# The front of a gated-linear-attention block by pairs of tiles: gates in halves, values between transposes, queries ahead of decays

**Profiler page.** How to read it: one execution, slowest core, us unless ns; L and a number is a source line. 1 busy time by engine, 2 the same in 40 slices (tenths; PEclk the granted TensorE clock), 3 DMA queues, 4 the chain that set the end, 5 groups by cost and what they waited for, 6 DMA issues and landing times.

```text
span 111.3 us, 2359 instructions
## 1 busy us (share of the span) xinstructions
PE 104.7 (94%) x807; PEld 78.9 (71%) x807; DVE 80.1 (72%) x277; ACT 65.0 (58%) x128; POOL 41.8 (38%) x77
## 2 busy tenths in 40 slices
PE   6999899999999999999999999999999999999940
PEld 6967379676567677864458676557679999999930
DVE  2988919997594949664579776496898475656881
ACT  4754678873384695939963272345477756555350
POOL 6676300005031243332149956044246463030570
PEclk9999999999999999999999999999999999999999
DMA  2975620001211000000000000000000000303015
GB/s 59 276 180 163 170 69 0 0 10 43 51 26 24 3 0 6 0 0 0 6 0 3 0 3 0 6 0 0 0 0 0 0 0 6 94 0 94 0 36 155
DMA packets 7660, 4.12 MB, mean 37 GB/s; under 512 B 1889, under 2 KB 7201, under 8 KB 7649
## 3 DMA queue, kind: packets, MB, share of 16 engines
q1 hardware_dynamic: 6896, 3.77, 12.7%
q10 hardware_dynamic: 752, 0.21, 0.8%
HBM read 2.54 MB, written 1.05 MB: 32 GB/s over the span
## 4 chain that ended last, share of the span: by engine, by line
PE 73%; DVE 12%; POOL 5%; ACT 4%; issue 3%; POOLq 1%; DVEq 0%; ACTq 0%
PE banks L603 10%; PE banks L642 10%; PE banks L568 9%; PE banks L576 5%; PE banks L497 4%; PE banks L419 4%; PE banks L435 4%; PE banks L628 3%; PE banks L630 3%; POOL x_rs L317 3%; PE banks L445 3%; PE banks L474 3%; PE banks L527 2%; DVE att L1060 2%; DVE xh L1008 2%
## 5 line engine op out<-in xcount | busy, mean ns | idle before, releaser
L897 ACT ACTIVATE hid<-banks,b_col,alpha 128x512 f32<-128x512 f32 x16 | 12.2, 776 | 7.6 <-PE banks L630 7.6
L327 POOL TENSOR_SCALAR_AFFINE_SELECT att<-att 128x256 f32<-128x256 f32 x16 | 5.9, 407 | 25.0 <-ACT att L817 25.0
L642 PEld LDWEIGHTS banks<-bin2T,hid 128*128 128x128 f32 x96 | 12.4, 191 | 0.9
L642 PE MATMUL banks<-bin2T,hid 128*128 128x128 f32 x96 | 12.6, 275 | 0.0
L603 PEld LDWEIGHTS banks<-w_down,act_T 128*128 128x128 f32 x64 | 8.2, 191 | 4.1 <-issue 3.2
L380 POOL TENSOR_TENSOR ln_rs<-ln_ve,minus_half 128x1 f32<-128x1 f32 (+1 forms) x7 | 5.3, 754 | 11.9 <-DVE ln_ve L1261 11.8
L862 ACT ACTIVATE gate_s<-banks 128x512 f32<-128x512 f32 x8 | 4.7, 596 | 8.6 <-PE banks L568 8.6
L1198 DVE TENSOR_TENSOR act_T<-banks,gate_s 128x512 f32<-128x512 f32 x8 | 5.4, 689 | 5.9 <-PE banks L576 3.4
L376 POOL TENSOR_TENSOR k_up<-qk,b_row 128x128 f32<-128x128 f32 x16 | 7.0, 467 | 5.4 <-DVE qk L1233 5.4
L603 PE MATMUL banks<-w_down,act_T 128*128 128x128 f32 x64 | 8.6, 278 | 0.0
L568 PE MATMUL banks<-nT,w_gu 128*128 128x512 f32 x16 | 8.2, 593 | 0.0
(11 more groups left out here) (157 smaller groups left out, 256.3 us busy)
## 6 DMA issues: line engine op xcount, KB each, us to landing
xs<-_attn_hidden_states_dram SPq DMA_DIRECT2D x8, 128.0 KB, 3.1
out_dram<-xh SPq DMA_DIRECT2D x3, 256.0 KB, 2.3
w_in<-in_L_ffn_w_dram SPq DMA_DIRECT2D x2, 256.0 KB, 3.6
k_up<-qk SPq DMA_DIRECT2D x12, 32.0 KB, 2.0
out_dram<-xh SPq DMA_DIRECT2D x3, 64.0 KB, 2.2
gu_in<-in_L_attn_W_gate_dram SPq DMA_DIRECT2D x1, 176.0 KB, 3.2
gu_in<-in_L_attn_W_up_dram SPq DMA_DIRECT2D x1, 176.0 KB, 3.1
w_down<-in_L_attn_W_down_dram SPq DMA_DIRECT2D x2, 64.0 KB, 2.5
```

What stands on the lines that cost most here:

```text
L327: ins = pool.affine_select(out=part, in_=part, compare_op=ALU.is_ge, fill=0.0, base=0, pattern=[[0, TB], [1, P]], channel_multiplier=-1)
L642: ins = pe.matmul(ffn_ps(c, t), hid[:, n % 4, cols(t)], bin2T[:, j, :], start=(j == 0 and t == 0), stop=(j == NF - 1), skip_group_check=True)
L897: act.activation(hid[:, n % 4, :], hid_ps[n % 3], ACT.Gelu, bias=b1_col[:, j:j + 1], scale=alpha1[:, j:j + 1]).then_inc(S["hid_ok"], 1)
```

**Timings so far.**

| what | value |
|---|---|
| time, median of 3 runs | 113.04 us |
| time of the profiled execution | 113.05 us |
| its span | 111.3 us |
| TensorE busy | 104.7 us (94%) |
| VectorE busy | 80.1 us (72%) |
| ScalarE busy | 65.0 us (58%) |
| GpSimd busy | 41.8 us (38%) |
| chain that ended last, by engine | TensorE 73%, VectorE 12%, GpSimd 5%, ScalarE 4%, issue 3% |

**Task.**

```python
x = hidden_states
h = _rms(x, attn_norm_w)
q, k, v = (h @ Wq, h @ Wk, h @ Wv)
glog = jax.nn.log_sigmoid(h @ Wgk1 @ Wgk2 + bgk2) / GATE_LOGIT_NORMALIZER
o = _gla_chunk(q, k, v, glog, NUM_HEADS)   # chunks of 64, b = cumsum(glog), qe = q * exp(b) ...
g_out = (h @ Wg).reshape(o.shape)
o = _rms(o, gnorm_w) * (g_out * jax.nn.sigmoid(g_out))
attn_out = o.reshape(x.shape[0], x.shape[1], -1) @ Wo
x2 = attn_out + x
...
x = _layernorm(x + _L0_attn_ref(...), axis=-1)
x = _layernorm(x + _L0_ffn_ref(...), axis=-1)
```

**Patch.** Six things change. Chunk 0's transposes go to two banks, one for each pair of tiles, each pair is copied out by itself, and chunk 0's gate matmul runs in two halves. The squares and the root of chunk 1 go by pairs, and chunk 2's squares are split around chunk 1's scaling. The first half of `project_vz(1)` runs between the transposes of chunks 2 and 3, and `project_g(1)` one place earlier. `project_qk(0)` runs ahead of `decay(0)`. GpSimd's two memsets wait until the query and key weights are scaled. The gate weights have a semaphore of their own and are scaled ahead of x's last tile on ScalarE; two `keep_busy` matmuls around chunk 0's transposes go, and the decay weights' product goes ahead of these transposes.

```diff
-        def xT_ps(c):
-            return bank(c % 2)
+        def xT_ps(c, t=0):
+            return bank(3 if c == 0 and t >= TB else c % 2)
...
-        x_parts = [(0, TB), (TB, TC)] + [(c * TC, (c + 1) * TC) for c in range(1, NC)]
+        x_parts = [(i, i + TB) for i in range(0, 2 * TC, TB)] + [(c * TC, (c + 1) * TC) for c in range(2, NC)]
...  GpSimd
                 pool.tensor_tensor(x_rs[:, i:e], x_ve[:, i:e], minus_half[:, 0:e - i], ALU.pow)\
                     .then_inc(S["xrs_ok"], 1)
+            pool.wait_ge(S["w_qk_ok"], 1)
             pool.memset(w_down[:, 2:4, :], 0.0).then_inc(S["down_zero"], 1)
             pool.memset(act_mix[:, :, :], 0.0).then_inc(S["mix_zero"], 1)
...  TensorE
-                    ins = pe.transpose(xT_ps(c)[:, cols(t)], xh[:, c * TC + t, :], ident[:, :])
+                    ins = pe.transpose(xT_ps(c, t)[:, cols(t)], xh[:, c * TC + t, :], ident[:, :])
+                    if c == 0 and t == TB - 1:
+                        ins.then_inc(S["xT_pe"], 1)
                 ins.then_inc(S["xT_pe"], 1)
...
             def project_g(c):
                 if c == 0:
                     pe.wait_ge(S["w_g_ok"], 1)
-                pe.wait_ge(S["xT_ok"], c + 1)
+                    pe.wait_ge(S["xT_ok"], 1)
+                    pe.matmul(g_ps(c)[:, halves(0)], w_g[:, :], xT[:, c, halves(0)], start=True, stop=True)
+                    pe.wait_ge(S["xT_ok"], 2)
+                    pe.matmul(g_ps(c)[:, halves(1)], w_g[:, :], xT[:, c, halves(1)], start=True, stop=True)\
+                        .then_inc(S["g_pe"], 1)
+                    return
+                pe.wait_ge(S["xT_ok"], c + 2)
...
-            def project_vz(c):
+            def project_vz(c, a=0, z=TC):
...
-                for t in range(TC):
+                for t in range(a, z):
                     ins = pe.matmul(vz_ps(c)[:, t // TB, t % TB, :], xT[:, c, cols(t)], w_vz[:, :],
                                     start=True, stop=True)
-                ins.then_inc(S["vz_pe"], 1)
+                if z == TC:
+                    ins.then_inc(S["vz_pe"], 1)
...
-            keep_busy(3)
-            turn_x(0)
+            keep_busy(2)
             pe.wait_ge(S["gk1T_ok"], 1)
             pe.wait_ge(gk2_w_in, 16)
             pe.matmul(bank(6)[:, 0:DK], gk1T[:, :], gk2_in[:, :], start=True, stop=True).then_inc(S["gkw_ps"], 1)
-            keep_busy(1)
+            turn_x(0)
             project_g(0)
             turn_x(1)
             project_vz(0)
+            project_g(1)
             turn_x(2)
-            project_g(1)
+            project_vz(1, 0, TB)
             turn_x(3)
             project_g(2)
             project_g(3)
-            project_vz(1)
+            project_vz(1, TB, TC)
             project_vz(2)
             project_vz(3)
+            project_qk(0)
             decay(0)
-            project_qk(0)
             decay(1)
             project_qk(1)
...  ScalarE
+            def copy_xT0(a):
+                act.wait_ge(S["xT_pe"], a + 1)
+                act.activation(xT[:, 0, halves(a)], xT_ps(0, a * TB)[:, halves(a)], ACT.Copy).then_inc(S["xT_ok"], 1)
...
-            scale_x()
             act.wait_ge(anw_in, 16)
-            act.wait_ge(vg_w_in, 32)
+            act.wait_ge(g_w_in, 16)
             act.activation(w_g[:, :], w_in[:, 2 * DK + DV:2 * DK + 2 * DV], ACT.Copy, scale=anw[:, 0:1])\
                 .then_inc(S["w_g_ok"], 1)
-            copy_xT(0)
+            scale_x()
+            copy_xT0(0)
+            copy_xT0(1)
+            act.wait_ge(v_w_in, 16)
             act.activation(w_vz[:, 0:DV], w_in[:, 2 * DK:2 * DK + DV], ACT.Copy, scale=anw[:, 0:1])\
                 .then_inc(S["w_v_ok"], 1)
             silu_g(0)
             copy_xT(1)
+            silu_g(1)
             copy_xT(2)
-            silu_g(1)
             copy_xT(3)
...  VectorE
-                if c == 0 or z == TC:
+                if c <= 1 or z == TC:
                     ins.then_inc(S["xve_ok"], 1)
...
             squares_x(1, TB, TC)
-            squares_x(2, 0, TC)
-            scale_x(1, 0, TC)
+            squares_x(2, 0, TB)
+            scale_x(1, 0, TB)
+            scale_x(1, TB, TC)
             dve.wait_ge(anw_in, 16)
             dve.wait_ge(S["gkw_ps"], 1)
             dve.tensor_scalar(w_vz[:, DV:VZ], bank(6)[:, 0:DK], anw[:, 0:1], None, ALU.mult).then_inc(S["w_z_ok"], 1)
+            squares_x(2, TB, TC)
             squares_x(3, 0, TC)
             scale_x(2, 0, TC)
             scale_x(3, 0, TC)
```

More of the change, by code:

```diff
@@ L191, in gla_block_and_binary_ffn @@
         x_in = [sem(f"x_in{b}") for b in range(NB)]
-        anw_in, attn_w_in, vg_w_in, gk1_w_in, gk2_w_in = sem("anw_in"), sem("attn_w_in"), sem("vg_w_in"), sem("gk1_w_in"), sem("gk2_w_in")
+        anw_in, attn_w_in, gk1_w_in, gk2_w_in = sem("anw_in"), sem("attn_w_in"), sem("gk1_w_in"), sem("gk2_w_in")
+        g_w_in, v_w_in = sem("g_w_in"), sem("v_w_in")
         z_bias_in, wo_w_in, mlp_w_in = sem("z_bias_in"), sem("wo_w_in"), sem("mlp_w_in")
@@ L390, in turn_x @@
             def turn_x(c):
-                pe.wait_ge(S["xh_dve"], c + (1 if c == 0 else 2))
+                pe.wait_ge(S["xh_dve"], (1, 4, 5, 6)[c])
                 if c >= 2:
-                    pe.wait_ge(S["xT_ok"], c - 1)
+                    pe.wait_ge(S["xT_ok"], c)
                 for t in range(TC):
@@ L427, in decay @@
                     pe.wait_ge(S["dsum_ok"], 1)
-                    pe.wait_ge(S["xT_ok"], NC)
+                    pe.wait_ge(S["xT_ok"], NC + 1)
                 else:
@@ L763, in _ @@
             act.dma_start(gk2_in[:, :], Wgk2).then_inc(gk2_w_in, 16)
-            act.dma_start(w_in[:, 2 * DK + DV:2 * DK + 2 * DV], Wg).then_inc(vg_w_in, 16)
-            act.dma_start(w_in[:, 2 * DK:2 * DK + DV], Wv).then_inc(vg_w_in, 16)
+            act.dma_start(w_in[:, 2 * DK + DV:2 * DK + 2 * DV], Wg).then_inc(g_w_in, 16)
+            act.dma_start(w_in[:, 2 * DK:2 * DK + DV], Wv).then_inc(v_w_in, 16)
             act.wait_ge(S["warm_ok"], 1)
@@ L776, in scale_x @@
                 ins.then_inc(S["xh_act"], 1)
+            def copy_xT0(a):
+                act.wait_ge(S["xT_pe"], a + 1)
+                act.activation(xT[:, 0, halves(a)], xT_ps(0, a * TB)[:, halves(a)], ACT.Copy).then_inc(S["xT_ok"], 1)
             def copy_xT(c):
-                act.wait_ge(S["xT_pe"], c + 1)
+                act.wait_ge(S["xT_pe"], c + 2)
                 act.activation(xT[:, c, :], xT_ps(c), ACT.Copy).then_inc(S["xT_ok"], 1)
@@ L999, in squares_x @@
                                                    ALU.add, x_ve[:, i:i + 1])
-                if c == 0 or z == TC:
+                if c <= 1 or z == TC:
                     ins.then_inc(S["xve_ok"], 1)
             def scale_x(c, a, z):
-                dve.wait_ge(S["xrs_ok"], 1 + a // TB if c == 0 else c + 2)
+                dve.wait_ge(S["xrs_ok"], 2 * c + 1 + a // TB if c <= 1 else c + 3)
                 for t in range(a, z):
```

**Estimate beforehand.** In the first 29 us one chain bounds: x's scaling, the fourth chunk's transposes, then unresting TensorE. Values end 1.0 us earlier, the swap takes most back, leaving 0.36 us: 113.04 - 0.36 = 112.68 us, range 112.2 to 113.1.

**Effect.** About level: a run takes 0.44% less time than it did.

The kernel after the change takes 112.72 us (median of 9 runs, 112.36 to 114.64); before it took 113.05 us (median of 9). The ratio is 0.9956 with a 95% interval of [0.9941, 0.9971], so the change saves 0.0044 x 113.05 = 0.50 us. Some executions took 1 to 3 us more than the fastest of their kernel, 13 of 48 in the five kernels that have the other edits of the change and 3 of 72 in the three that do not, from a cause that no run here settles; the ratio leaves out the two of them that are among the nine above.

The account below looks back on a forecast made before the run.

Parts of the forecast that it names:

- The scaling: VectorE's scaling of x's last chunk, 1.65 us for four tiles: holding both memsets back should remove about 0.78 us.
- The last transposes: Chunk 3's transposes on TensorE, at 12.65 us before: estimated to start at 12.35 us, 0.3 us earlier.
- The filling: Half of chunk 1's values on TensorE, put ahead of the last transposes: 0.67 us less of values behind them.
- The swap: Queries ahead of the first decay: 0.86 us before it, ScalarE's 0.60 us eviction laid bare, leaving 0.36 us gain.
- What follows the front: TensorE and VectorE work started by the queries: nothing there should swallow the gain of 0.36 us.
- The way to a slower kernel: Last transposes do not move, the bare eviction costs more than the filling saves: 0.24 us, 113.3 us; chance of slower 0.14.

**Why the prediction was right in its sum and off in three of its terms.**

The prediction was 112.68 us and a gain of 0.36 us; the median is 112.72 us, and the saving by the compared runs is 0.50 us. The main cause is the one that it put first, with a larger share than it gave it: GpSimd's two memsets, of 0.31 and 0.95 us, no longer stand in the way of VectorE's scaling of the last chunk of x. With the memsets held back in the kernel before and nothing else changed, the time was 112.38 us (0.9933 of before). With everything else changed and the memsets back in place it was 113.17 us (1.0012). Holding back two instructions that have no part in the work around them accounts for all of the saving; what the other edits win and lose beside them sums to nothing or a small loss.

- **The scaling.** The step was that 0.78 us of scaling goes. It ends at 11.77 us instead of 12.60, 0.83 us earlier. The mechanism is now shown as well: with the larger memset made twice as wide it took 0.85 us longer, the two scalings beside it took 852 and 853 ns longer, and the time rose by 0.78 us. The Trainium skill, "SBUF — State Buffer", section "Who interferes with whom", says that VectorE in a two-port mode and GpSimd share a port pair as an exclusive lock, and that the later one fully blocks. The memsets' rows agree: beside them two scalings took 1193 and 1057 ns, the others near 280. No run shows which mode VectorE was in.
- **The last transposes.** For the start of chunk 3's transposes on TensorE the estimate was 12.35 us and the measurement 11.99. The step took TensorE's free time of 12.2 us, added the filling and let the work by pairs of tiles give back half a microsecond. More came back: chunk 1's transposes started at 8.24 us instead of 8.85, and the next gates could be done before chunk 2's transposes. So the values ended 1.36 us earlier instead of 1.0.
- **The filling.** The step credited half of chunk 1's values, moved ahead of the last transposes, with 0.67 us on the path. In the trace the values behind the transposes take 3.40 us instead of 4.04, so the size is right. But the gain holds only beside the swap, the queries put ahead of the first decay: without the filling, swap in place, the kernel took 113.23 us (1.0010). Without both, the trace's last queries of the front, the first 29 us, end at 28.25 us against 28.57 with both. The filling also delays the last transposes, from 11.81 us to 11.99, and with them the first decay logits on VectorE, from 17.12 to 17.25.
- **The swap.** The step said that the queries cost 0.86 us ahead of the first decay, that ScalarE's eviction is laid bare, and that this takes 0.64 of the 1.0 us back. The rows are there: 0.86 us of queries, then an eviction of 0.61 us for which TensorE waits, 0.77 us with handovers, where the step had 0.60 and a short handover. But undoing the swap moved the last queries of the front by only 0.18 us (28.39 against 28.57). Without the swap the first decay waits 0.26 us for its logits, which stand behind the last gates and a table load of 1.28 us in ScalarE's list; behind this wait it takes 1.16 us instead of 0.91; and the next queries wait for VectorE's product, which hardly moves (20.27 against 20.29 us). The step counted TensorE's list alone.
- **What follows the front.** The step said that nothing later swallows the gain. In the traces 0.52 us at the last queries of the front became 0.56 us at the last output's issue. This held.
- **The way to a slower kernel.** It asked for last transposes that do not move, and they moved by 0.66 us. Its price of 0.24 us was also wrong by the prediction's own rows: it charged the queries ahead of the first decay and did not count that they no longer stand behind it. Added up as the main sum was, with 0.64 us for the eviction and its handover, the second decay would have started at 19.16 - 0.67 + 0.86 + 0.89 + 0.64 = 20.88 us, against 20.91 before: no loss.

So the sum came out near the measurement because its errors in part offset each other: the values ended 0.36 us earlier than it had them, and the bare eviction, with the handovers and the decay behind it, cost more than it had. That the median lies 0.04 us from the forecast is in part luck; the saving was 0.14 us larger. One finding weakens the picture and stays open: by the compared times the kernel without filling and swap has a wide interval (0.9962 [0.9923, 1.0001]); that it beats the whole change is read from one trace each.

**What to carry to other kernels.**

When a group of equal instructions takes twice as long in one place, ask for its shortest and longest members: if most keep their time and one or two stand still until another engine's instruction ends, suspect that instruction, and make it longer to test it. Work that only prepares something for later (a memset) belongs into a stretch where the other engine waits anyway, and one line that moves it can be worth as much as a new order of the whole stage. Before a new order is credited with a filled gap, follow the other engines' lists to the point that the gap leads to: here the decay logits set the first decay once the values end early enough, and the filling paid back only a part of what the swap had cost.

**What the runs showed of the hardware.**

A GpSimd instruction beside VectorE does not always block it. In the whole change GpSimd's second root of 128x4 elements ran until 10.86 us (8.88 + 1.98), with four of the eight scalings beside it, and none of the 15 scalings took more than 287 ns. Beside the memsets, the larger of them 128x1024, two took 1193 and 1057 ns; with 128x2048 in its place, 2045 and 1910. The Trainium skill, "SBUF — State Buffer", section "Who interferes with whom", has whichever instruction comes first hold the pair for its whole length. For this root the measurement decides otherwise, as far as GpSimd's durations, which are rough in this profile, can tell. Whether the root touches memory only briefly was not tried.
